# Second attention: PSUM operands for VectorE, two scalings and a subtraction on GpSimd, output squares on ScalarE, and new instruction orders

### What is the reference?

```python
def newtonschulz5(G, steps=2):
    a, b, c = (3.4445, -4.775, 2.0315)
    X = G.astype(jnp.bfloat16)
    X = X / (jnp.linalg.norm(X, axis=(1, 2), keepdims=True) + 1e-07)
    for _ in range(steps):
        A = X @ X.transpose(0, 2, 1)
        Bm = b * A + c * (A @ A)
        X = a * X + Bm @ X
    return X

def silu_backprop(dy, x):
    s = jax.nn.sigmoid(x)
    return dy * s * (1.0 + x * (1.0 - s))

def step(carry, inp):                       # 8 chunks of 64 tokens, scanned
    w0_, w1_, w2_ = carry
    gate = ki @ w0_; hb = ki @ w2_; sg = silu(gate); hidden = sg * hb
    dhidden = vi @ w1_.transpose(0, 2, 1)
    dhbm = dhidden * sg; dgate = dhidden * hb
    dgba = silu_backprop(dgate, gate)
    w1g = newtonschulz5(einsum(hidden * lr1i, vi))
    w0g = newtonschulz5(einsum(ki * lr0i, dgba))
    w2g = newtonschulz5(einsum(ki * lr2i, dhbm))
    w_ = w_ + wg                            # each of the three
    w_ = w_ / (norm(w_, axis=1) + 1e-05) * w_n
    oi = silu(qi @ w0_) * (qi @ w2_) @ w1_
# after the scan: out * rsqrt(mean(out * out) + 1e-05) * onorm_w, then @ W_proj
```

### What was edited?

Per unit: the reciprocal of the gradient norms and the gate gradient go to PSUM instead of SBUF, and the multiplications on DVE read them there. The scaling of two of the three weights goes from DVE (one instruction) to POOL (two). The one-minus-sigma goes from ACT to POOL. ACT no longer copies the output to SBUF and DVE no longer squares it: ACT squares it from PSUM with a running sum, and DVE normalises from PSUM. The lists of all four engines are put in a new order, with steps moved across the border of the period, and the first turn of the Newton iteration waits for both scalings. The three lists behind the loop are reordered in the same manner.

```diff
@@ TensorE
                 if kind == TURN and r == 0:
-                    pe.wait_ge(t_Xs, 2 * u.n + 1 + s)
+                    pe.wait_ge(t_Xs, 2 * u.n + 2)
             def turn_weight(u, m):
                 if m == 0:
-                    pe.wait_ge(t_wsum01, 4 * u.n + 4)
+                    pe.wait_ge(t_wscaled01, u.n + 1)
@@ TensorE pair_period
-                do(newton, u4, 1, 1, SQUARE)
-                do(project_v, u1)
-                do(newton, u3, 0, 1, TURN)
+                do(newton, u3, 0, 1, SQUARE)
+                do(turn_qk, u1)
+                do(turn_weight, u4, 1)
                 do(project_rows, u5)
-                do(newton, u4, 1, 1, NEXT)
-                do(newton, u3, 0, 1, GRAM)
-                do(turn_weight, u4, 0)
-                do(turn_qk, u1)
...
+                do(turn_weight, u3, 0)
+                do(total, u1)
@@ ScalarE
-            def one_minus(u):
-                act.wait_ge(t_act, 4 * u.n + 2)
-                act.activation(th[u.p][:], th[u.p][:], ACT.Copy, scale=-0.5, bias=0.5).then_inc(t_act, 1)
-
-            def keep_output(u):
+            def square_output(u):
                 act.wait_ge(t_outp, 4 * u.n + 3)
-                act.activation(o1[u.p][:].rearrange("p h d -> p (h d)"), bank[2 * u.p + 1][:, 0:2 * P], ACT.Copy).then_inc(t_outk, 1)
+                for h in range(H1):
+                    last = act.activation(o1[u.p][:, h, :], bank[2 * u.p + 1][:, h * P:(h + 1) * P], ACT.Square, accum_out=o1sum[u.p][:, h:h + 1])
+                last.then_inc(t_outk, 1)
@@ VectorE
+            def gate_grad(u):
+                return bank[2 * u.p + 1][:, 2 * P:].rearrange("p (h d) -> p h d", h=H1)
+
-                dve.tensor_tensor(dgate[u.p][:], back_part(u), hb1[u.p][:], ALU.mult).then_inc(t_back, 1)
+                dve.tensor_tensor(gate_grad(u), back_part(u), hb1[u.p][:], ALU.mult).then_inc(t_back, 1)
...
-                dve.scalar_tensor_tensor(RB[u.p][:, 0], th[u.p][:], 1.0, dgate[u.p][:], ALU.add, ALU.mult).then_inc(t_back, 1)
+                dve.scalar_tensor_tensor(RB[u.p][:, 0], th[u.p][:], 1.0, gate_grad(u), ALU.add, ALU.mult).then_inc(t_back, 1)
...
+            def grad_inverse(u):
+                return bank[2 * u.p + 1][:, 4 * P - 4 * NM:]
+
-                    dve.reciprocal(grn[u.p][:], gtot[u.p][:]).then_inc(t_gsum, 1)
+                    dve.reciprocal(grad_inverse(u), gtot[u.p][:]).then_inc(t_gsum, 1)
...
-                    by = grn[u.p][:, 0:8].rearrange("p (m i) -> p m i", m=2).unsqueeze(3).to_broadcast([P, 2, 4, P])
+                    by = grad_inverse(u)[:, 0:8].rearrange("p (m i) -> p m i", m=2).unsqueeze(3).to_broadcast([P, 2, 4, P])
                     dve.tensor_tensor(XX[u.p][:, 0:2, 0], XX[u.p][:, 0:2, 0], by, ALU.mult).then_inc(t_Xs, 1)
                 else:
-                    dve.tensor_tensor(XX[u.p][:, 2, 0], XX[u.p][:, 2, 0], spread(grn[u.p][:, 8:12], 4), ALU.mult).then_inc(t_Xs, 1)
+                    dve.tensor_tensor(XX[u.p][:, 2, 0], XX[u.p][:, 2, 0], spread(grad_inverse(u)[:, 8:12], 4), ALU.mult).then_inc(t_Xs, 1)
...
-            def scale_weights(u, s):
-                dve.wait_ge(t_wsum01, 4 * u.n + 3)
-                by = wsc[u.p][:, 0:8].rearrange("p (m i) -> p m i", m=2).unsqueeze(3).to_broadcast([P, 2, 4, P])
-                dve.tensor_tensor(wT[u.p][:, 0:2], wT[u.p][:, 0:2], by, ALU.mult).then_inc(t_wsum01, 1)
...
-            def sum_output(u):
-                dve.wait_ge(t_outk, 4 * u.n + 3)
-                for h in range(H1):
-                    last = squares(on1[u.p][:, h, :], o1[u.p][:, h, :], o1sum[u.p][:, h:h + 1])
-                last.then_inc(t_out, 1)
...
-                dve.tensor_tensor(on1[u.p][:], o1[u.p][:], spread(o1inv[u.p][:]), ALU.mult).then_inc(t_out, 1)
+                dve.tensor_tensor(on1[u.p][:], back_part(u), spread(o1inv[u.p][:]), ALU.mult).then_inc(t_out, 1)
@@ VectorE pair_period
-                do(newton, u3, 0, 0, NEXT)
-                do(norm_qk, u1, 0)
-                do(add_rows, u5)
-                do(weight_scale, u4, 0, 1)
-                do(newton, u4, 1, 1, SQUARE)
-                do(scale_weights, u4, 0)
+                do(sum_grads, u2, 0)
+                do(newton, u4, 1, 1, NEXT)
+                do(sum_grads, u2, 1)
                 do(norm_qk, u1, 1)
-                do(newton, u4, 1, 1, NEXT)
                 do(norm_qk, u1, 2)
-                do(sum_grads, u2, 0)
-                do(sum_grads, u2, 1)
                 do(newton, u3, 0, 1, SQUARE)
                 do(sum_weights, u4, 1)
                 do(grad_norm, u2, 0)
+                do(add_rows, u5)
                 do(newton, u3, 0, 1, NEXT)
...
@@ GpSimd
+            def one_minus(u):
+                pool.wait_ge(t_act, 3 * u.n + 2)
+                pool.tensor_scalar(th[u.p][:], th[u.p][:], -0.5, 0.5, ALU.mult, ALU.add).then_inc(t_less, 1)
+
+            def scale_weights01(u):
+                pool.wait_ge(t_wsum01, 3 * u.n + 3)
+                for m in range(2):
+                    by = wsc[u.p][:, 4 * m:4 * m + 4].unsqueeze(2).to_broadcast([P, 4, P])
+                    last = pool.tensor_tensor(wT[u.p][:, m], wT[u.p][:, m], by, ALU.mult)
+                last.then_inc(t_wscaled01, 1)
+
@@ GpSimd pair_period
-                do(root_qk, u1)
-                do(update, u4, 2)
-                do(root_grads, u2)
-                do(root_weights, u4, 1)
-                do(scale_weights, u4)
-                do(update, u3, 0)
-                do(update, u3, 1)
-                do(rate_keys, u1)
                 do(rate_hidden, u1)
+                do(root_weights, u3, 0)
                 do(inverse_output, u4)
-                do(root_weights, u3, 0)
+                do(root_qk, u0)
+                do(scale_weights01, u3)
+                do(update, u3, 2)
+                do(root_grads, u1)
+                do(root_weights, u3, 1)
+                do(update, u2, 0)
+                do(update, u2, 1)
+                do(scale_weights, u3)
+                do(rate_keys, u0)
+                do(one_minus, u0)
```

More of the change, by code:

```diff
@@ L308, in build @@
         QR, vv, qkT, vT, th, sg1, hb1, dgate, XX, Bm, w1p, wT, w02, LA = ([] for _ in range(14))
-        nq, nqr, gsum, gtot, gnb, grn, wsum, wrt, wsc, o1sum, o1inv = ([] for _ in range(11))
+        nq, nqr, gsum, gtot, gnb, wsum, wrt, wsc, o1sum, o1inv = ([] for _ in range(10))
         small = ((nq, "nq", [4], F32), (nqr, "nqr", [4], F32), (gsum, "gsum", [NM * 4], F32), (gtot, "gtot", [NM * 4], F32),
-                 (gnb, "gnb", [NM * 4], BF16), (grn, "grn", [NM * 4], F32), (wsum, "wsum", [NM * 4], F32), (wrt, "wrt", [NM * 4], F32),
+                 (gnb, "gnb", [NM * 4], BF16), (wsum, "wsum", [NM * 4], F32), (wrt, "wrt", [NM * 4], F32),
                  (wsc, "wsc", [NM * 4], F32), (o1sum, "o1sum", [2], F32), (o1inv, "o1inv", [2], F32))
@@ L349, in build @@
         ns_pe, ns_act, ns_dve = ([sem(f"newton_{e}{p}") for p in range(NP)] for e in ("PE", "ACT", "DVE"))
-        t_upd, t_wsq, t_wsum01, t_wsum2, t_wroot, t_wturn, t_wturn2, t_wk, t_wk2, t_wscaled = (sem("t_" + n) for n in (
-            "w_added w_squares w01_norms w2_norms w_root w01_turned w2_turned w01_kept w2_kept w2_scaled").split())
-        t_outp, t_outk, t_out, t_oinv, t_y, t_yadd = (sem("t_" + n) for n in "outputs outputs_kept mixed_normed o_inv y y_added".split())
+        t_upd, t_wsq, t_wsum01, t_wsum2, t_wroot, t_wturn, t_wturn2, t_wk, t_wk2, t_wscaled, t_wscaled01 = (sem("t_" + n) for n in (
+            "w_added w_squares w01_norms w2_norms w_root w01_turned w2_turned w01_kept w2_kept w2_scaled w01_scaled").split())
+        t_outp, t_outk, t_out, t_oinv, t_y, t_yadd, t_less = (sem("t_" + n) for n in "outputs outputs_kept mixed_normed o_inv y y_added one_less".split())
         STAGES = 6
@@ L1125, in pair_period @@
                 do(grads, u1, 1)
+                do(newton, u3, 1, 1, SQUARE)
+                do(newton, u2, 0, 1, TURN)
+                do(project_v, u0)
                 do(turn_output, u4)
+                do(newton, u3, 1, 1, NEXT)
+                do(newton, u2, 0, 1, GRAM)
+                do(turn_weight, u3, 0)
+                do(total, u1)
             for p in range(EARLY, NP):
@@ L1139, in _ @@
                 pair_period(n)
[L1140 to L1145, removed]
+            newton(x13, 0, 1, SQUARE)
             turn_qk(x15)
-            newton(x13, 0, 1, SQUARE)
-            total(x14)
             turn_weight(x12, 1)
+            newton(x13, 0, 1, NEXT)
             turn_v(x15)
-            newton(x13, 0, 1, NEXT)
+            gate_queries(x12)
             gates(x15)
-            gate_queries(x12)
+            newton(x13, 1, 0, TURN)
+            newton(x13, 1, 0, GRAM)
             hidden_back(x15)
[L1155 to L1158, removed]
             newton(x14, 0, 0, TURN)
             newton(x13, 1, 0, SQUARE)
+            turn_mixed(x12)
+            turn_weight(x12, 2)
+            newton(x13, 1, 0, NEXT)
```

(199 more changed lines are left out.)

113 lines of the change are left out of this document (40 added, 73 removed).

### What did one profiled run look like?

The page is one execution under the profiler, slowest core; times in us unless marked ns, Lnnn a source line. Parts: engine busy times, 40 slices in busy tenths (PEclk is TensorE's granted clock), DMA queues, the critical chain, the costliest instruction groups (busy, mean ns, idle before and its releaser), DMA issues.

```text
span 1891.2 us, 43450 instructions
## 1 busy us (share of the span) xinstructions
PE 1745.8 (92%) x14326; PEld 1287.8 (68%) x14326; DVE 1495.0 (79%) x3475; ACT 1210.2 (64%) x2889; POOL 1073.4 (57%) x1096
## 2 busy tenths in 40 slices
PE   5999899999999999999999999999876887788788
PEld 4477567777777777777777777777664555565666
DVE  4322599999999999999999999999655898789863
ACT  1124477777777777777777777777544676667653
POOL 1500057777777777766666666666632666567631
PEclk8999999999999999999999999999857999989999
DMA  9323111010010110100000000000000000000032
GB/s 312 135 94 104 43 30 31 24 38 25 27 36 20 33 36 19 34 28 14 25 28 14 25 28 14 25 28 14 1 1 0 1 1 1 1 1 1 1 98 71
DMA packets 58669, 69.23 MB, mean 37 GB/s; under 512 B 10607, under 2 KB 47231, under 8 KB 58367
## 3 DMA queue, kind: packets, MB, share of 16 engines
q1 hardware_dynamic: 55511, 59.46, 10.6%
q0 software_dynamic: 3072, 8.65, 1.4%
HBM read 51.00 MB, written 17.10 MB: 36 GB/s over the span
## 4 chain that ended last, share of the span: by engine, by line
PE 81%; DVE 10%; ACT 5%; POOL 2%; issue 1%; DMA 0%; SPq 0%; DVEq 0%; ACTq 0%; POOLq 0%
PE banks L689 19%; PE banks L830 7%; PE banks L786 4%; PE banks L805 3%; PE banks L709 3%; PE banks L717 3%; PE banks L814 3%; PE banks L701 3%; PE banks L760 3%; PE banks L642 2%; PE banks L746 2%; PE banks L754 2%; PE banks L753 2%; PE banks L959 2%; PE banks L661 2%; PE banks L970 2%
## 5 line engine op out<-in xcount | busy, mean ns | idle before, releaser
L689 PE MATMUL banks<-xnT,hw 128*128 128x512 f32 x768 | 413.9, 622 | 1.7 <-DVE cv L1839 1.7
L1880 DVE CAST_PREDICATED MM<-lmask,banks 128x512 bf16<-128x512 uint32 x384 | 272.8, 710 | 63.4 <-PE banks L754 42.4
L1355 ACT ACTIVATE T<-banks 128x256 bf16<-128x256 f32 x384 | 147.1, 383 | 226.4 <-PE banks L746 213.7
L1839 DVE SCALAR_TENSOR_TENSOR cv<-banks,hc,cv 128x510 f32<-128x510 f32 (+2 forms) x384 | 277.7, 737 | 6.0 <-ACT cv L1305 5.3
L2402 POOL TENSOR_TENSOR X<-X,yrow 128x512 f32<-128x512 f32 x128 | 161.2, 1281 | 74.8 <-ACT yrow L1387 74.8
L746 PEld LDWEIGHTS banks<-MM,Gb 128*128 128x128 bf16 x1536 | 92.3, 98 | 86.7 <-issue 49.6
L830 PE MATMUL banks<-ho,OT 128*128 128x256 f32 x512 | 144.8, 407 | 0.0
L754 PEld LDWEIGHTS banks<-MM,T 128*128 128x128 bf16 x1536 | 104.3, 98 | 55.6 <-issue 31.9
L1839 DVE SCALAR_TENSOR_TENSOR cv<-banks,hcv,cv 128x510 f32<-128x510 f32 (+2 forms) x192 | 141.0, 734 | 0.8 <-ACT cv L1305 0.7
L2368 POOL TENSOR_TENSOR kn<-nsum,half_pos 128x4 f32<-128x4 f32 x64 | 65.5, 1024 | 125.6 <-DVE nsum L1851 125.6
L754 PE MATMUL banks<-MM,T 128*128 128x64 bf16 x1536 | 136.6, 193 | 0.0
(11 more groups left out here) (322 smaller groups left out, 4987.3 us busy)
## 6 DMA issues: line engine op xcount, KB each, us to landing
MM<-in_eye SPq DMA_DIRECT2D x64, 256.0 KB, 2.6
slot_rows<-zeros SPq DMA_DIRECT2D x1, 5304.0 KB, 20.5
xs<-slot_rows SPq DMA_DIRECT2D x13, 408.0 KB, 3.9
slot_out<-ye SPq DMA_DIRECT2D x13, 384.0 KB, 2.7
hw<-in_hw SPq DMA_DIRECT2D x16, 256.0 KB, 3.6
wgu<-in_wgu SPq DMA_DIRECT2D x1, 2816.0 KB
w1c<-in_ew SPq DMA_DIRECT2D x16, 176.0 KB
X<-in_x SPq DMA_DIRECT2D x4, 512.0 KB, 5.6
```

The source lines that it names most:

```text
L689: ins = pe.matmul(PROJ[t][:], hw[:, kk, t, :], xnT[:, kk, u.b * BLK:(u.b + 1) * BLK], start=(kk == 0), stop=(kk == KD - 1))
L1355: act.activation(strips(T1[:].rearrange("p i t -> p (i t)"), LEVELS[lv], 0, 1), grams_bank(u)[:, 0:TILES * 64].rearrange("p (k e) -> p k e ...
L1839: dve.scalar_tensor_tensor(o, y, taps_of(t)[:, TAPS - 1 - i:TAPS - i], o, ALU.mult, ALU.add).then_inc(dve_conv, 1)
L1880: dve.copy_predicated(dst, m, ps).then_inc(dve_mm, 1)
```

### How fast was the old version?

| what | value |
|---|---|
| median of 3 runs | 1888.04 us (1885.06 to 1889.91) |
| profiled execution, own time | 1893.04 us |
| its span | 1891.2 us |
| busy over the whole span | PE 1745.8, DVE 1495.0, ACT 1210.2, POOL 1073.4 us |
| busy in 1530 to 1560 us (30 us) | PE 24.85, DVE 26.44, ACT 21.86, POOL 20.55 us |
| granted TensorE clock in that stretch | 1.00 |
| chain of waits in 1590 to 1700 us | DVE `X` L2140 at 1599.14, 1626.00, 1652.85, 1680.49 us |

### What did the forecast say?

It took DVE's list to set the second attention's period, with PE and POOL the limits afterwards. 16 periods of 2.0 us (32) plus four of 4 us (16) minus 8 gave 40 us less, 1848 us; 8 in 10 between 1826 and 1876.

### Did it help?

Faster: a run takes 2.5% less time than it did.

The changed kernel takes 1841.3 us (median of 4 runs, 1836.86 to 1844.08) against 1887.99 us before: a ratio of 0.9752 with a 95% interval of 0.9728 to 0.9775, or 46.7 us less. The profiled execution has a span of 1839.9 us against 1891.2 us, 51.3 us less.

A forecast was written before the change was run, and what follows sets the result against it.

The forecast's parts named there:

- The PSUM operand gives back 1.7 us a period on the scalings: Second attention, two gradient scalings on DVE (1.97 and 1.64 us): an operand in PSUM should give back about 1.7 us.
- DVE's list falls by 4.2 us, from 20.1 to 16 us: Second attention, DVE's work per period: scaling of two weights, output squares and PSUM operands together take off about 4.2 us.
- POOL rises from 15.6 to 18.3 us and becomes a limit beside PE: Second attention, per period: POOL gains two 1.04 us scalings and a subtraction, reaching about 18.3 us; PE has 18.9.
- The feared way to a slower end: POOL's scalings and fuller list hold up PE in 16 periods, say by 1 us net: 1904 us; slower had 0.08.
- DVE's list sets the period: Second attention, 22.8 us periods: DVE, busy 26.4 of 30 us and in most of the chain, sets the period.
- A plain period becomes 20.8 us: Second attention: new period of 20.8 us, 2.0 less, since PE and POOL cannot be packed without gaps; 16 periods, 32 us.
- Each of four row periods gives 4 us more than a plain one: Four 26.8 us periods that project rows: DVE's 4.1 us wait goes, about 4 us each beside the 2.0, 16 us.
- 8 us taken off for the first and last periods: First and last periods, where latency and the experts' matmuls rule: 8 us subtracted from the summed gain.

### Why was the prediction right, and where it was not?

The main cause of the measured 46.7 us is that two operands of DVE moved from SBUF to PSUM, above all that of the gradient scalings. On DVE they read both operands from SBUF while POOL worked there too, took 1.97 and 1.64 us in most units, and stood in the chain of waits; with one operand in PSUM they take 1.22 and 0.68 us. With the two operands in PSUM alone the kernel took 1861.5 us, 25.0 us less than before; with only these operands put back into SBUF the changed kernel took 1869.1 us, about 28 us more than its 1841.3 us. The second operand, the gate gradient, was not tried apart from the first. The new orders alone gave 10.0 us, and in the new orders two of the moved jobs, the scaling of two weights and the output squares, gave 11 to 12 us.

- **The forecast, 40 us less, 1848 us, range 1826 to 1876.** It came out at 1841.3 us, in the range and on the forecast side. Part of that is luck: one term was too large and two steps missed, as told below, while the ends and the clock gave more than forecast.
- **The PSUM operand gives back 1.7 us a period on the scalings.** Right: 0.75 and 0.96 us. Where the PSUM operands stood alone, the plain period (one without a row projection) fell by 1.7 us, from 22.79 to 21.07 us. That POOL's presence is the reason was shown by holding back POOL's updates in the kernel before: the second scaling fell from 1.64 to 0.68 us with its operands unchanged, and the first took 1.23 us in a unit where POOL stood idle.
- **DVE's list falls by 4.2 us, from 20.1 to 16 us.** This step missed. Over whole periods DVE was busy 20.9 us before (the 20.1 us came from 30 us that are no whole number of periods) and 17.5 us of 20.54 us after, 3.4 us less. Part of what was won was lost again next door: the scaling of q and k went from 0.68 to 1.07 us, since in the new order it meets an update on POOL, and a step of 128x4 ahead of it from 0.16 to 0.50 us beside a POOL scaling.
- **POOL rises from 15.6 to 18.3 us and becomes a limit beside PE.** This missed as well. POOL is busy 16.3 us of the period, against 15.9 us before. It took on 2.5 us of work, but the meeting costs both sides, and without it its three updates fell from 1.67 to 1.16 us each on average and its two products of keys and rates from 0.83 to 0.61 us. The feared way to a slower end, POOL's scalings holding up PE, did not come: between 1500 and 1590 us no POOL instruction stands in the chain of waits any more. PE with 18.1 us of 20.54 us is indeed the fullest engine.
- **DVE's list sets the period.** Only half right. DVE held the largest share of the chain of waits before, 9.3 us of 22.79, but not most of it, and of the jobs taken off it the scaling of two weights stood in it in the row periods alone. With PSUM operands and all three jobs moved, but in the old orders, DVE had 2.3 us less work in 30 us than with the PSUM operands alone, and the kernel took 1863.1 us against 1861.5 us, no gain: the jobs taken off DVE stood outside the chain of a plain period by then, and the step ahead of the gate product, 1.39 us instead of 1.02 us beside POOL's updates, came into it. In the new orders two of these jobs were worth 11 to 12 us: with them back on DVE the changed kernel took 1852.2 us, and the scaling of two weights stood in the chain with 1.14 us. It is the order that decides whether work taken off an engine comes off the path.
- **A plain period becomes 20.8 us.** Measured 20.54 us, 2.25 us less instead of 2.0.
- **Each of four row periods gives 4 us more than a plain one.** Mis-sized: they fell from 26.86, 26.85, 27.64 and 27.64 us to 22.05 us, 20.8 us together where 24 were forecast. The wait of DVE for the row projection fell from 4.1 to 0.6 us as forecast, but the projection itself stays in the chain of waits, with 1.73 us on PE. At an unchanged clock a row period thus gave 2.6 us more than a plain one, not 4; the two longer ones gave another 0.8 us, as the granted clock was 0.88 in them before and is 1.00 now. The new orders alone, with everything else put back, removed the same wait, and the kernel took 1876.4 us, 10.0 us less.
- **8 us taken off for the first and last periods.** Mis-sized the other way. For the first two intervals between gradient copies, the last one and what follows it, the sum had 4 periods of 2.0 us less 8 us, nothing. They gave 0.6, 5.8 (24.79 to 19.02 us) and 3.6 us, 10.0 us together, and that more than makes up for the row periods. The clock has a part in it that no run separates: it was 0.88 in that last interval and 0.91 behind it before, and is 1.00 in both now, where PE's busy time for the same 514 matmuls behind the last copy fell from 82.7 to 75.9 us. The prediction had no term for the clock.

### What carries over to other kernels?

Where two neighbouring DVE instructions of one kind do not scale with their width (1.97 us for 1024 and 1.64 us for 512 columns), look at what POOL does at that moment: an operand that DVE itself makes can go to PSUM, and both engines get shorter. Its price here was that PE had to leave that bank alone until both scalings were done. Delaying POOL instead only moves the meeting to the next DVE instruction with two SBUF operands, and cost 10.6 us here. Shortening the list of the busiest in-order engine pays only if its order lets it use the time: test the order and the work together, as each alone can show little (10.0 us for the orders, nothing for the three moved jobs in the old orders, 11 to 12 us for two of them in the new ones).

### What did the runs show of the hardware that was not expected?

The meeting of DVE and POOL in SBUF prolongs even tiny DVE steps. With the updates held back, the mean of the output squares (128x2, one SBUF tensor in) took 0.65 us, from 1542.49 to 1543.14 us, and not 0.15 us as in the kernel before; beside it POOL multiplied two SBUF tensors until 1543.11 us. In the changed kernel the 128x4 step on q and k took 0.50 us, until 1540.79 us, beside POOL scalings that ran until 1540.76 us, and 0.16 us before. Neither was tried by itself. Squaring on ACT with a running sum costs more than the width says: 0.28 us for 128 columns and another 0.21 us for reading the sum, so two heads together take longer than the 0.38 us of the copy that they replace.
